# Another order of TensorE's work in the last attention of a four-layer gated transformer kernel

**Trace summary.** One profiled execution on the slowest core, in us unless ns is written; L12 is line 12 of the kernel. 1 busy time (PEld: TensorE's weight loads), 2 busy tenths in 40 slices (PEclk: granted clock), 3 DMA queues, 4 the chain that ended last, 5 costly groups with the idle time before them and its releaser, 6 DMA issues. The chain is left out here.

```text
span 1841.9 us, 24566 instructions
## 1 busy us (share of the span) xinstructions
PE 1439.1 (78%) x8078; PEld 989.0 (54%) x8078; DVE 1063.7 (58%) x2546; ACT 716.5 (39%) x1398; POOL 526.0 (29%) x756
## 2 busy tenths in 40 slices
PE   4899983699998759747776378478889999948784
PEld 2666653355555535523333275245777778844773
DVE  3676754322223243588886633778899888843212
ACT  2454531111110311178886121266666767611100
POOL 1121110000000000101111134377788888712012
PEclk9899986799999869875555588779899999968997
DMA  5000000333321011039999354111100100014363
GB/s 195 1 0 0 0 0 22 83 100 80 99 81 40 1 52 34 1 71 183 183 187 156 143 184 127 40 47 35 58 24 24 32 16 1 1 60 185 118 253 128
DMA packets 182059, 140.29 MB, mean 76 GB/s; under 512 B 143084, under 2 KB 161356, under 8 KB 179660
## 3 DMA queue, kind: packets, MB, share of 16 engines
q1 hardware_dynamic: 173436, 101.08, 22.8%
q0 software_dynamic: 5728, 33.95, 5.3%
q10 hardware_dynamic: 2800, 4.06, 0.6%
HBM read 94.09 MB, written 9.31 MB: 56 GB/s over the span
## 5 line engine op out<-in xcount | busy, mean ns | idle before, releaser
L2275 POOL TENSOR_SCALAR qs<-qs,neg_mean,rstdh 128x128 f32<-128x128 f32 x384 | 215.9, 576 | 3.4
L853 PE MATMUL psum<-xT,wgu 128*128 128x512 f32 x384 | 175.0, 599 | 5.0 <-DMA wd<-in_L_dn 5.0
L237 POOL TENSOR_TENSOR rstd<-ve,mhalf 128x4 f32<-128x4 f32 x20 | 20.5, 1026 | 546.5 <-DVE ve L225 546.5
L2858 DVE TENSOR_REDUCE m<-psum 128x1 f32<-128x1024 f32 x128 | 151.4, 1219 | 28.8 <-PE psum L2782 27.0
L2828 ACT ACTIVATE pi<-psum,nb,sq 128x1024 uint16<-128x1024 f32 x128 | 153.0, 1200 | 21.6 <-POOL nb L2846 20.8
L886 DVE TENSOR_TENSOR hT<-psum,silu 128x512 f32<-128x512 f32 x48 | 33.2, 691 | 186.7 <-ACT silu L876 186.7
L177 PE MATMUL psum<-ident,norm 128*128 128x128 f32 x144 | 34.4, 425 | 108.6 <-ACT norm L252 88.4
L853 PEld LDWEIGHTS psum<-xT,wgu 128*128 128x128 f32 x384 | 73.8, 193 | 78.7 <-issue 70.9
L876 ACT ACTIVATE silu<-psum 128x512 f32<-128x512 f32 x48 | 28.7, 597 | 220.8 <-PE psum L853 220.8
L2782 PE MATMUL psum<-kT,qT 64*128 64x512 bf16 x256 | 76.9, 599 | 30.3 <-ACT pi L2828 27.5
L1779 POOL TENSOR_TENSOR rstdh<-veh,mhalf 128x4 f32<-128x4 f32 x40 | 40.3, 1007 | 182.1 <-DVE veh L1688 182.1
(11 more groups left out here) (372 smaller groups left out, 3229.1 us busy)
## 6 DMA issues: line engine op xcount, KB each, us to landing
experts<-in_L_w SPq DMA_DIRECT2D x16, 608.0 KB, 6.3
wgu<-in_L_gu SPq DMA_DIRECT2D x30, 256.0 KB, 2.7
by_row<-L_comb SPq DMA_DIRECT2D x16, 384.0 KB, 4.4
by_row<-L_comb SPq DMA_DIRECT2D x16, 256.0 KB, 4.7
raw<-in_L_wproj SPq DMA_DIRECT2D x8, 512.0 KB, 3.6
L_outs<-xg SPq DMA_DIRECT2D x31, 128.0 KB, 1.8
wd<-in_L_dn SPq DMA_DIRECT2D x24, 128.0 KB, 2.5
L_wq<-in_L_wq SPq DMA_DIRECT2D x1, 2048.0 KB, 20.9
```

Source lines behind the costliest of these rows:

```text
L853: last = nc.tensor.matmul(c.psum[:, 2 * half + side, :], wgu[:, u, k, side * P:(side + 1) * P], c.xT[:, k, half * HALF:(half + 1) * HALF], ...
L2275: last = g.tensor_scalar(part, part, neg_mean[:, n % 2, col:col + 1], rstd[:, n % 2, col:col + 1], ALU.add, ALU.mult)
L2858: g.tensor_reduce(m[:, h:h + 1], c.psum[:, 2 * ((i * H + h) % 3):2 * ((i * H + h) % 3) + 2, :], XY, ALU.max).then_inc(max_ready, 1)
```

**Old kernel.**

| what | us |
|---|---|
| median of three runs | 1847.94 |
| the profiled execution | 1843.67 |
| its span | 1841.9 |
| TensorE matmuls, busy | 1439.1 (78%) |
| VectorE, busy | 1063.7 (58%) |
| ScalarE, busy | 716.5 (39%) |
| GpSimd, busy | 526.0 (29%) |
| one crossed step in the middle (start of its projections to those of the next, 1450.90 to 1463.30) | 12.40 |
| one uncrossed step after a `take` (1341.73 to 1355.81) | 14.08 |

**Computes.**

```python
ln_out = _ln(hidden_states, ln_w, ln_b)
q  = _ln(_fp8_linear_pertensor(ln_out, wq, wq_scale, q_in_scale).reshape(b, s, g, hpg, d), qln_w, qln_b)
k  = _ln(_fp8_linear_pertensor(ln_out, wk, wk_scale, k_in_scale).reshape(b, s, g, d), kln_w, kln_b)
v  = _fp8_linear_pertensor(ln_out, wv, wv_scale, v_in_scale).reshape(b, s, g, d)
core = _gqa(q, k, v).reshape(b, s, nh * d)
qx = _ln(_fp8_linear_pertensor(ln_out, wqx, wqx_scale, qx_in_scale).reshape(b, s, g, hpg, d), qxln_w, qxln_b)
kx, vx = jnp.split(jnp.einsum('bsi,oi->bso', cond, w_kv_x), 2, axis=-1)
kx = _ln(kx.reshape(b, sc, g, d), kxln_w, kxln_b)
xout = _gqa(qx, kx, vx.reshape(b, sc, g, d)).reshape(b, s, nh * d)
catq = _div_clamp_fp8(jnp.concatenate([core, xout], axis=-1), proj_smooth)
return jnp.einsum('bsi,oi->bso', catq, wproj) * (proj_in_scale * proj_w_scale)
```

**Modification.** On TensorE, the transpose of tile `i-1`'s keys goes between the second and the third projection of tile `i`; the transpose of the probabilities and that of the first half of the queries follow the fourth; the output product of tile `i-4` comes after them, ahead of the transpose of the second half of the queries. On ScalarE the store of the transposed keys moves from behind the four evacuations (and the weight work) to between the second and the third evacuation. No instruction is added or taken away.

```diff
                 for i in range(NS + 4):
                     if live(i):
-                        for j in range(4):
-                            project(i, j)
-                    if live(i - 4):
-                        output(i - 4)
+                        project(i, 0)
+                        project(i, 1)
                     if live(i - 1):
                         turn(i - 1, 0)
+                    if live(i):
+                        project(i, 2)
+                        project(i, 3)
                     if live(i - 2):
                         turn_probs(i - 2)
                     if live(i - 1):
                         turn(i - 1, 1)
+                    if live(i - 4):
+                        output(i - 4)
+                    if live(i - 1):
                         turn(i - 1, 2)
                     if live(i - 2):
                         values(i - 2)
...
                         exps(i - 2)
                     if live(i):
                         evacuate(i, 1)
+                    if live(i - 1):
+                        store(i - 1, 0)
+                    if live(i):
                         evacuate(i, 2)
                         evacuate(i, 3)
                     made = prepared_in(i)
...
                             high_part(made)
-                    if live(i - 1):
-                        store(i - 1, 0)
                     if live(i - 2):
                         store_probs(i - 2)
```

**Outcome.** The kernel now needs 0.65% more time.

The changed kernel is slower. Its median is 1856.29 us (1847.47 to 1862.15, 20 runs) against 1842.43 us (1838.12 to 1854.17, 20 runs) before: a ratio of 1.0065 with a 95% interval of 1.0048 to 1.0081, or 9 to 15 us. The profiled execution took 1861.85 us, its span is 1860.1 us.

The account below looks back on a forecast made before the run. TensorE was taken to pace the second half (busy 39.7 of 40 us), VectorE and the weight pieces the first 11 steps. A gain of 21 x 0.7 = 15 us, with none counted early, gave 1833 us, range 1819 to 1850.

Parts of the forecast that it names:

- The early steps: First 11 steps, paced by VectorE and the weight pieces: waits for the probabilities mostly under VectorE's own time, no gain counted.
- the seven takes: Places in the first 11 steps, each followed by a TensorE wait for the probabilities of up to 2 us.
- A gain of 0.7 us in each of 21 later steps: Steps 11 to 31: TensorE's short waits for ScalarE mostly filled or hidden, 21 x 0.7 = 15 us.
- The four idle times that were summed: TensorE's waits ahead of third projection 0.22, last query transpose 0.29, values 0.17, scores 0.20: 0.88 of 12.40 us a crossed step.
- GpSimd, with little slack, keeps a part: Some of steps 11 to 31: GpSimd, with 5 us of slack in 40, keeps part of the gain.
- The strongest way to the other side: Seven waits land in full, 14 us; GpSimd's normalised keys come too late for the early transpose, eating the rest: 1852 us.

**Why the prediction was wrong.**

The prediction was 1833 us, from a gain of 0.7 us in each of 21 steps and no loss elsewhere; the kernel took 1856 us, 14 more than before. The change stayed within 1%, as was held most likely, but as a loss and not as the forecast gain.

The main cause is the place of the output product. Moved alone, behind the transpose of the probabilities, it took the kernel from 1842.17 to 1854.29 us; put back, with all else of the change kept, the kernel took 1836.46 us, against 1856.29 with it. TensorE works its list in order, so behind a transpose that waits for VectorE the product waits too; VectorE, also in order, then comes to the residual add that needs this product, and stands still. The two engines that had worked side by side take turns. TensorE's waits for the probabilities rose from 8.1 to 35.6 us (weight loads and matmuls counted together), VectorE's waits for the output product from 8.5 to 39.8 us. Not all of these waits cost time: in the last eight tiles' steps VectorE waited 0.62 to 0.65 us each, and the steps were still shorter than before.

Point by point:

- *The early steps neither gain nor lose, as the wait for the probabilities lies mostly under VectorE's own time.* This step failed. The wait itself was foreseen, but not that VectorE would have to wait for what stands behind it. In the step that projects tile 10 TensorE waited 1.68 us for the probabilities, the output product came after, and VectorE then waited 2.96 us. Tiles 8 to 12 lost 6.3 us: counted from the first tile's statistics, the change was 2.27 us behind the kernel before at tile 8 and 8.60 at tile 12. With the output product alone put back the same tiles gained 1.5 us (1.63 ahead at tile 8, 3.15 at tile 12), so its place cost 7.9 us there, in one profiled execution each. The number of takes doesn't tell the loss: up to tile 8, with six of the seven takes behind it, the change lost only 2.3 us, while it lost 2.69 us from tile 10 to 11, behind a take, and 2.55 from tile 11 to 12, behind none. The crossed steps ahead of tile 8 have longer third and fourth projections (3.65 us at full clock, against 2.4 in the uncrossed ones), which cover more of the time in which the probabilities are made; no run tests this by itself. The dearest steps, those of tiles 10 and 11, are uncrossed ones in which GpSimd makes a weight piece while VectorE makes the probabilities.
- *The drain.* It wasn't in the sum at all. The last four steps have no projections, so the loop of the two engines lies bare: 33.85 us became 39.83. With the output product put back in these steps alone the drain took 31.07 us, and the kernel 8.2 us less (1848.06 against 1856.29).
- *A gain of 0.7 us in each of 21 later steps, 15 us in all.* The term was mis-sized even where it held: tiles 12 to 31 gained 3.2 us in all, and 3.7 with the output product alone put back. In that kernel the idle times of a crossed step ahead of the third projection and ahead of the last query transpose (0.22 and 0.29 us before) are gone, and yet the steps from tile 18 to 23 took 12.14 us on average where they had taken 12.24. The four idle times that were summed are those of the weight load, which runs beside the matmuls; by the matmuls' own rows TensorE was idle for 0.30 of 40 us before (1440 to 1480), an estimated 0.09 us in a step. So most of the 0.88 us wasn't time that TensorE stood still; the ends of matmuls are modelled in the profile, so this fits the small gain but isn't an exact bound. After the change the idle time of 0.17 us ahead of the values also stayed. In an uncrossed step a wait of 0.43 us for the probabilities and one of VectorE of 0.62 us for the output product came in place of the waits for ScalarE, and the step fell only from 10.83 to 10.63 us. This is that step in the timeline after:

```profile
1579.14 0.72 DVE L2356 TENSOR_TENSOR probs<-probs,mx 128x512 f32<-128x512 f32 x1
...
1579.91 0.42 PEld L2105 LDWEIGHTS psum<-ident,probs 128*128 128x128 f32 x4 [0.43 <-DVE probs L2356]
...
1580.74 1.94 PEld L2129 LDWEIGHTS psum<-wp,attnT 128*128 128x128 f32 x16
...
1582.93 0.48 DVE L2370 SCALAR_TENSOR_TENSOR resid<-psum,out_scale,resid 128x256 f32<-128x256 f32 x1 [0.62 <-PE psum L2129]
```

- *GpSimd, with little slack, keeps a part.* The crossed steps with weight pieces did gain nothing: they took 12.2 us before and after. In the timeline after, the key transpose waits for GpSimd, whose own chain fills the step (0.79 us of waiting for VectorE, 2.27 for the power, about 6.7 for normalising, 2.38 for the weight piece, together 12.1). That GpSimd is what kept the gain is read from these rows; no run tests it:

```profile
1475.67 0.42 PEld L2087 LDWEIGHTS psum<-ident,qs 128*128 128x128 f32 x4 [0.35 <-POOL qs L2280]
...
1479.54 2.38 POOL L2271 TENSOR_TENSOR wk<-raw,wk 128x1024 fp32r<-128x1024 f32 x1
...
1482.71 2.27 POOL L2276 TENSOR_TENSOR rstdh<-veh,mhalf 128x12 f32<-128x12 f32 x1 [0.79 <-DVE veh L2341]
```

- *The strongest way to the other side: seven waits of 2 us in full and the gain eaten by GpSimd, 1852 us.* Near in size, but by luck. The terms don't give 1852: from 1848 us, 14 us of waits and no gain left make 1862. And what the runs showed is another sum: the waits in tiles 8 to 12 and two in the drain, each paid once by TensorE and once by VectorE.

Two things made the loop dearer. First, VectorE's last operation on the probabilities takes 0.72 us alone, but 2.37 us beside GpSimd's weight piece (1353.92 to 1356.28), behind which it ended by 0.55 us. Before, it took 2.83 us in that step beside the same piece, and TensorE didn't wait for it, as the output product ran meanwhile. The Trainium skill, in "SBUF — State Buffer", section "SBUF: two separate sides", says that the port pair that VectorE and GpSimd share is "an exclusive lock, not a bandwidth split", which an operation of VectorE with two inputs from SBUF also needs; by that rule it waits for GpSimd's and then runs its own time, and the trace agrees in the main (0.55 us were left of 0.72). Second, in the drain, TensorE's clock. After the change the four output products there took 13.7 us (2.67, 3.76, 3.51, 3.75), the last three behind stretches in which TensorE stood still for 2.7 to 4.0 us. The granted clock was 0.50, 0.56 and 0.50 in these three, that is at or near the lower of the two levels of 1.2 and 2.4 GHz. With the product put back in the drain they took 9.8 us (2.12, 2.12, 2.13, 3.42), the first three at a granted clock of 1.00, so their own durations make up 3.9 of the 8.8 us that this gave back. Before, they took 11.6 us (2.12, 2.11, 3.75, 3.65), so they make up 2.1 of the 6.0 us that the change lost there. The Trainium skill, in "TensorE: Matmul & The Clock Gate", section "What's actually happening", says that "the default state is throttled, and activity releases the throttle"; the trace agrees for these products. In the step of tile 10 the low clock alone doesn't bring the wait: the output product took 3.70 us after the change, 3.44 with it put back, 2.05 before, and only with the change did VectorE wait for it. But it lengthened that wait: an estimated 1.65 of the 2.96 us are the difference of 3.70 and 2.05. What either of the two costs the kernel as a whole wasn't measured by itself.

**What to carry to other kernels.**

When work is moved within an engine's fixed order, ask not only whether its own inputs are ready at the new place, but what it now stands behind, and who waits for its result: if an engine that feeds the thing ahead of it also waits for the thing behind it, work that ran side by side becomes a loop. Work that depends on neither belongs ahead of a wait, as its cover, not behind it. Sum the fill and the drain of a pipeline apart from its steady steps: the covering work is missing there, and here the drain alone took half of the loss that the profile shows.

**What the runs showed of the hardware that was not expected.**

TensorE's clock after the same kind of wait differed from kernel to kernel. In the step of tile 10 TensorE stood still for 3.0 us ahead of the fourth projection before the change, and the output product behind it ran at a granted clock of 1.00 (2.05 us); with only the output product put back the same wait was 2.8 us, and the product ran at 0.56 (3.44 us). In the drain before the change shorter waits, of 1.5 and 1.9 us for the probabilities, were each followed by a product with the values at a granted clock of 0.50 (2.08 us, against 1.16 in the steps ahead). So a duration on TensorE that grows by two thirds right behind a wait isn't by itself a sign of the change under test.
